# A decoder layer on one core: QKV made with its columns on the partitions and rotated by VectorE, decoding and weight loads placed anew

## The edit

Stage 1 now takes the tokens in four groups of 512. x comes from DRAM with its features on the partitions (`x_cols`, arranged on the host as `ctx_cols` was), and w_qkv's columns are reordered so that a chunk of 256 holds the even columns of 8 heads and then the odd ones. A pair of banks receives even and odd columns by 512 tokens, the weights stationary and x moving; VectorE rotates both with six operations that read the banks and write `rot` and the banks themselves, ScalarE takes the high part, GpSimd the low, and four stores of 256 KB write it, each half of the rows. The values, which keep tokens on the partitions, are made last in each group with x stationary and 256 columns moving. The transposes of x and of the rotated tiles are gone. Six of the eight decodes remain in stage 1, in parts after each pair of banks; the other two stand in stage 3 between the rows of `fold`, and their f is transposed after rows 4 and 6. Loads of the first three units begin after group 0; in the last group four of Wo's rows are loaded, two after each of its pairs 1 and 2, two more after the last pair and two after the values; Wq's eight loads stand two by two between those of units.

```diff
-        CHUNK_BANK = (bank[0], bank[1], bank[2])
-        XPS = (bank[3], bank[4])
-        QPS = (bank[5], bank[6], bank[7])
-        QBLK = ((0, 4), (4, 8), (8, 10))
-        PIECE = (((0, 256, 0), (256, 512, 1)), ((512, 1024, 1),), ((1024, 1280, 1),))
+        PAIR_BANK = ((bank[0], bank[1]), (bank[2], bank[3]))
+        VBANK = (bank[4], bank[5])
+        FBANK = (bank[6], bank[7])
+        ORDER = [(g, c) for g in range(GROUPS) for c in range(PAIRS + 1)]
+        PARTS_OF = {(g, c): ((1, 1, 1, 1, 1, 1), (1, 1, 2, 1, 1, 1), (1, 1, 1, 1, 1, 1), (1, 1, 1, 1, 1, 0))[g][c] for g, c in ORDER}
+        PART_END = dict(zip(ORDER, itertools.accumulate(PARTS_OF[at] for at in ORDER)))
+        DECODED_AT = {b: next(i for i, at in enumerate(ORDER) if PART_END[at] >= 4 * b + 4) for b in range(EARLY)}
+        SPREAD_AT = {b: next(i for i, at in enumerate(ORDER) if PART_END[at] >= 4 * b + 1) for b in range(EARLY)}
+        F_TURN = {ORDER[i + 1]: b for b, i in DECODED_AT.items()}
+        LUT_LOAD = {ORDER[i]: b + 1 for b, i in DECODED_AT.items()}
+        PLANES_LOAD = {ORDER[i + 1]: b + 1 for b, i in SPREAD_AT.items()}
...
+        LATE_PARTS = {1: 1, 2: 2, 3: 2, 4: 2, 5: 1}
+        F_FOLD, LATE_FBANK = {4: BATCH - 2, 6: BATCH - 1}, (bank[7], bank[4])
...
-            load_x(0, 0)
             for kt in range(KT):
-                rows = w_qkv[kt * P:(kt + 1) * P, :]
-                sp.dma_start(w_in[:, kt, KCOLS:ROPE], rows[:, 0:HEADS * HD]).then_inc(w_ld[kt], 16)
-                ends = w_in[:, kt, :].rearrange("p (s c) -> p s c", c=KCOLS)[:, 0:QKV // KCOLS:QKV // KCOLS - 1, :]
-                sp.dma_start(ends, rows[:, HEADS * HD:QKV].rearrange("p (s c) -> p s c", c=KCOLS))\
-                  .then_inc(w_ld[kt], 16)
-                if kt == 1:
-                    load_x(1, 1)
-            sp.dma_start(tab[:, :, :, :], rope.rearrange("(j p) t c -> p j t c", p=P)).then_inc(tab_ld, 16)
-            load_planes(0)
-            load_lut(0)
+                sp.dma_start(w_in[:, 0, kt, :], w_qkv[:, 0, kt, :]).then_inc(xw_ld[kt], 16)
+                load_x(0, kt)
+            for c in range(1, PAIRS + 1):
+                sp.dma_start(w_in[:, c, :, :], w_qkv[:, c, :, :]).then_inc(w_ld[c - 1], 16)
+                if c == 1:
+                    sp.dma_start(tab[:, :, :], rope[:, :, :]).then_inc(tab_ld, 16)
+                    load_planes(0)
+                    load_lut(0)
...
-            def store_q(n):
-
-                for i, (t, ready, count, stored) in enumerate(((qT_hi, qT_hi_ready, 3, qhi_st), (qT_lo, qT_lo_ready, 3, qlo_st))):
-                    wait_alone(sp, ready, count * n + count)
-                    sp.dma_start(qk_scr[i].rearrange("(c p) s -> p c s", p=P)[:, :, bass.ds(n * P, P)],
-                                 t[:, :, :].bitcast(F32)).then_inc(stored, 16)
+
+            def store_pair(g, c):
+
+                n = PAIRS * g + c
+                slot, base = n % 2, KCOLS + CHUNK * c if c < PAIRS - 1 else 0
+                sp.wait_ge(r_lo_ready, n + 1)
+                for i, half, t in ((0, 0, 1), (0, 1, 3), (1, 0, 0), (1, 1, 2)):
+                    rows = qk_scr[i, base:base + CHUNK, g * GROUP:(g + 1) * GROUP].rearrange("(p t) s -> p t s", t=2)
+                    sp.dma_start(rows[:, half, :], rot[:, slot, t, :]).then_inc(r_stored[slot], 16)
+
+            def store_v(g, j):
+
+                sp.wait_ge(v_copied, 2 * g + j + 1)
+                sp.dma_start(v_scr[g * GROUP + j * SEQ:g * GROUP + (j + 1) * SEQ, :].rearrange("(t p) c -> p t c", p=P),
+                             v_st[:, :, :]).then_inc(v_stored, 16)
...
+            def decode_loads(at):
+
+                if at in F_TURN:
+                    store_f(F_TURN[at])
+                if at in PLANES_LOAD:
+                    sp.wait_ge(codes_ready, 2 * PLANES_LOAD[at])
+                    load_planes(PLANES_LOAD[at])
+                if at in LUT_LOAD:
+                    sp.wait_ge(pick_step, PICKS * LUT_LOAD[at])
+                    load_lut(LUT_LOAD[at])
...
+            def load_wq(dts):
+                for dt in dts:
+                    sp.dma_start(wq_in[:, dt, :], wq[dt * P:(dt + 1) * P, :]).then_inc(wq_ld, 16)
+
+            for g in range(GROUPS):
+                for c in range(PAIRS - 1):
+                    decode_loads((g, c))
+                    store_pair(g, c)
+                    if g == GROUPS - 1 and c in (1, 2):
+                        sp.wait_ge(b_done, PAIRS * g + c)
+                        load_wo(range(2 * c + 2, 2 * c + 4))
+                if g < GROUPS - 1:
+                    for kt in range(KT):
+                        load_x(g + 1, kt)
+                decode_loads((g, PAIRS - 1))
+                if g == GROUPS - 1:
+                    store_pair(g, PAIRS - 1)
+                for j in range(2):
+                    store_v(g, j)
+                decode_loads((g, PAIRS))
+                if g < GROUPS - 1:
+                    store_pair(g, PAIRS - 1)
+                if g == 0:
+
+                    sp.wait_ge(r_stored[0], 64 * 3)
+                    sp.wait_ge(r_stored[1], 64 * 2)
+                    sp.wait_ge(v_stored, 32)
+                    for unit in range(3):
+                        load_unit(0, unit, False)
+
+
+            sp.wait_ge(r_ready, PAIRS * GROUPS)
+            load_unit(0, 3, False)
+            sp.wait_ge(b_done, PAIRS * GROUPS)
+            load_wo(range(0, 2))
+            sp.wait_ge(x_used, KT * GROUPS)
+            load_wo(range(2, 4))
...
             load_unit(0, 4)
-            load_wo(range(3, 6))
-            store_f(BATCH - 1)
             load_unit(0, 5)
-            load_wo(range(6, KT))
-            sp.wait_ge(f_stored, 32 * BATCH)
-            sp.wait_ge(qhi_st, 16 * TILES)
-            sp.wait_ge(qlo_st, 16 * TILES)
+            sp.wait_ge(f_stored, 32 * EARLY)
+            for slot in range(2):
+                sp.wait_ge(r_stored[slot], 64 * PAIRS * GROUPS // 2)
+            sp.wait_ge(v_stored, 32 * GROUPS)
             for st in range(2):
-                sp.wait_ge(v_stored[st], 16 * BATCH)
                 load_y1(0, st)
             load_unit(0, 6)
+            load_wq((0, 1))
             load_unit(0, 7)
-            for dt in range(KT):
-                sp.dma_start(wq_in[:, dt, :], wq[dt * P:(dt + 1) * P, :]).then_inc(wq_ld, 16)
-                if dt % 4 == 3:
-                    load_unit(1, dt // 4)
+            load_wq((2, 3))
+            load_unit(1, 0)
+            load_wq((4, 5))
+            load_unit(1, 1)
+            load_wq((6, 7))
...
+            for m in range(2, KT):
+                load_wk(m)
+                if m == 4:
+                    sp.wait_ge(codes_ready, 2 * (BATCH - 1))
+                    load_planes(BATCH - 1)
+                if m == 5:
+                    sp.wait_ge(pick_step, PICKS * (BATCH - 1))
+                    load_lut(BATCH - 1)
+                if m == 6:
+                    store_f(BATCH - 2)
+            sp.wait_ge(pick_step, PICKS * BATCH)
             for t in range(GT):
                 load_x1(0, t)
-            for m in range(2, KT):
-                load_wk(m)
+            store_f(BATCH - 1)
...
-            def turn_q(n, g):
-
-                lo, hi = QBLK[g]
-                pe.wait_ge(turned_ready[g], n + 1)
-                wait(pe, qT_lo_ready, 3 * n + g - 2)
-                for i in range(lo, hi):
-                    mm = nc.tensor.transpose(QPS[g][:, (i - lo) * P:(i - lo + 1) * P], turned[:, i * P:(i + 1) * P], ident[:, :])
-                mm.then_inc(qps_ready[g], 1)
-
-            def turn_f(b, banks=XPS):
+            def turn_f(b, banks=FBANK):
 
                 pe.wait_ge(pick_step, PICKS * b + PICKS)
-                turn(pick[0][:, :].bitcast(F32), banks, fps_ready)
-
-            def stage1_batch(b, first, last):
-                for j in range(2):
-                    n = 2 * b + j
-
-                    def qkv(c, kt):
-                        return product(CHUNK_BANK[c][:, :], xT_hi[:, j, kt, :], xT_lo[:, j, kt, :],
-                                       w_hi[:, kt, c * BANK:(c + 1) * BANK], w_lo[:, kt, c * BANK:(c + 1) * BANK],
-                                       kt == 0, kt == KT - 1)
-
-                    def turn_x():
-
-                        pe.wait_ge(x_ld[1 - j], 16 * b + 16 * (j + 1))
-                        if j == 0 and not first:
-                            pe.wait_ge(f_lo_ready, 2 * b)
-                        turn(x_st[:, 1 - j, :], XPS, xps_ready)
-
-                    pe.wait_ge(xT_lo_ready, n + 1)
-                    if first and j == 0:
-                        for kt in range(KT):
-                            pe.wait_ge(w_lo_ready, kt + 1)
-                            for c in range(3):
-                                mm = qkv(c, kt)
-                                if kt == KT - 1:
-                                    mm.then_inc(qkv_done[c], 1)
-                            if kt == 5:
-                                turn_x()
```

(334 more changed lines are left out.)

193 lines of the change are left out of this document (58 added, 135 removed).

## What the kernel has to compute

```python
def _apply_rope(x):
    ...
    x1 = x[..., 0::2]
    x2 = x[..., 1::2]
    r1 = x1 * cos - x2 * sin
    r2 = x1 * sin + x2 * cos
    return jnp.stack([r1, r2], axis=-1).reshape(x.shape)
...
qkv = x @ w_qkv                      # (8, 256, 1024) @ (1024, 1536)
xq, xk = _apply_rope(xq), _apply_rope(xk)
probs = softmax(where(causal, xq @ xk.T * scale, -inf))
attn = (probs @ values) @ w_o
x = layernorm(x + attn)
Q, K = x @ Wq + bq, ctx @ Wk + bk
x = layernorm(x + softmax(Q @ K.T * scale2) @ ctx)
w_l = take_along_axis(lut4, idx)     # idx: 4 bits from 4 planes
y = where(norm(x) > 64, y_h, x @ w_l.T) + bias
x = layernorm(x + y)
```

## Where the time went without the edit

| | before |
|---|---|
| median of three executions | 1388.21 us |
| the profiled execution, its own time | 1388.76 us |
| its span in the profile | 1387.0 us |
| TensorE busy over the span | 1321.6 us (95%) |
| VectorE busy over the span | 924.8 us (67%) |
| ScalarE, GpSimd busy over the span | 549.7, 543.5 us |
| mean granted clock of TensorE | 0.971 |

### Its profile

The page is one execution under the profiler, slowest core; times in us unless marked ns, Lnnn a source line. Parts: engine busy times, 40 slices in busy tenths (PEclk is TensorE's granted clock), DMA queues, the critical chain, the costliest instruction groups (busy, mean ns, idle before and its releaser), DMA issues.

```text
span 1387.0 us, 25843 instructions
## 1 busy us (share of the span) xinstructions
PE 1321.6 (95%) x8086; PEld 1070.3 (77%) x8086; DVE 924.8 (67%) x2558; ACT 549.7 (40%) x1633; POOL 543.5 (39%) x467
## 2 busy tenths in 40 slices
PE   7799999999679999999999999999999999999998
PEld 6687777787557777777777778788888888788886
DVE  6988888988787888887888422225353534666665
ACT  4222222222677777877777211224242423200000
POOL 1534343434545565556556100043544442222221
PEclk9899999999769999999999999999999999999999
DMA  7334334334793444434343421202424154522222
GB/s 252 91 116 142 120 116 127 96 119 134 223 260 92 128 117 128 129 116 141 117 125 106 159 84 46 76 1 77 167 77 167 62 182 183 203 88 86 83 86 76
DMA packets 161916, 169.84 MB, mean 122 GB/s; under 512 B 35520, under 2 KB 136128, under 8 KB 161856
## 3 DMA queue, kind: packets, MB, share of 16 engines
q1 hardware_dynamic: 161856, 169.07, 38.4%
HBM read 112.40 MB, written 56.62 MB: 122 GB/s over the span
## 4 chain that ended last, share of the span: by engine, by line
PE 67%; issue 13%; DVE 12%; POOL 3%; ACT 1%; SPq 1%; DMA 1%; DVEq 0%; POOLq 0%; ACTq 0%
PE bank L727 13%; PE bank L569 12%; PE bank L571 12%; PE bank L570 12%; PE bank L673 7%; DVE pick L1327 5%; PE bank L660 4%; POOL x2b L1790 3%; PE bank L700 2%; DVE pick L1316 2%; PE bank L704 2%; DVE rot_s L1278 2%; PE bank L578 1%; PE bank L837 1%; DVE qT_lo L1241 1%
## 5 line engine op out<-in xcount | busy, mean ns | idle before, releaser
L1718 POOL TENSOR_TENSOR prob<-prob,rinv 128x512 f32<-128x512 f32 x192 | 206.7, 1077 | 174.8 <-DVE rinv L1386 174.5
L1038 ACT ACTIVATE prob<-bank,nmax 128x256 f32<-128x256 f32 (+1 forms) x512 | 211.3, 427 | 98.1 <-DVE nmax L1378 88.5
L1378 DVE CUSTOM_DVE_ANT_0 bank<-bank,mask 128x256 f32<-128x256 f32 (+1 forms) x512 | 168.8, 380 | 6.2 <-PE bank L660 3.5
L569 PE MATMUL bank<-w_hi,xT_hi 128*128 128x512 f32 x384 | 157.4, 410 | 4.1 <-DVE w_lo L1241 4.1
L571 PE MATMUL bank<-w_hi,xT_lo 128*128 128x512 f32 x384 | 152.7, 398 | 0.0
L570 PE MATMUL bank<-w_lo,xT_hi 128*128 128x512 f32 x384 | 152.2, 396 | 0.0
L1684 POOL TENSOR_TENSOR rot_c<-raw,tab 128x256 f32<-128x256 f32 (+1 forms) x64 | 83.7, 1317 | 166.1 <-ACT raw L969 126.4
L673 PE MATMUL bank<-ident,prob 128*128 128x128 f32 x768 | 129.3, 294 | 8.8 <-POOL prob L1718 8.4
L673 PEld LDWEIGHTS bank<-ident,prob 128*128 128x128 f32 x768 | 89.8, 147 | 44.4 <-issue 18.6
L660 PE MATMUL bank<-k,q 96*128 96x256 f32 (+1 forms) x512 | 108.6, 317 | 7.0 <-DMA vv<-v_scr 5.6
L969 ACT ACTIVATE raw<-bank 128x512 f32<-128x512 f32 (+1 forms) x48 | 25.3, 527 | 221.9 <-PE bank L571 221.7
(11 more groups left out here) (158 smaller groups left out, 3053.3 us busy)
## 6 DMA issues: line engine op xcount, KB each, us to landing
q<-qk_scr SPq DMA_DIRECT2D x192, 128.0 KB, 2.4
x_st<-x_scr SPq DMA_DIRECT2D x32, 512.0 KB, 4.0
qk_scr<-qT_hi SPq DMA_DIRECT2D x16, 640.0 KB, 3.8
qk_scr<-qT_lo SPq DMA_DIRECT2D x16, 640.0 KB, 3.9
x_st<-x SPq DMA_DIRECT2D x16, 512.0 KB, 3.4
f_scr<-pick SPq DMA_DIRECT2D x16, 512.0 KB, 5.1
y<-x SPq DMA_DIRECT2D x16, 512.0 KB, 3.5
x_scr<-y SPq DMA_DIRECT2D x16, 512.0 KB, 2.8
```

Source lines behind the costliest of these rows:

```text
L569: nc.tensor.matmul(o, l_hi, r_hi, start=first, stop=False)
L1038: mm = nc.scalar.activation(prob[:, k % 4, i * keys:(i + 1) * keys], SBANK[pos][:, i * keys:(i + 1) * keys], ACT.Exp, bias=nmax[:, k % 4, ...
L1378: mm = nc.vector.tensor_tensor_reduce(part, part, mask[:, 2 * P - keys:2 * P], 1.0, BIGGEST, ALU.add, ALU.min, nmax[:, k % 4, i:i + 1])
L1718: nc.gpsimd.tensor_tensor(pr, pr, rinv[:, k % 4, 0:n].unsqueeze(2).to_broadcast([P, n, keys]), ALU.mult)\
```

## Measured

The kernel now needs 2.5% less time.

The changed kernel takes 1353.17 us (median of four executions, 1351.39 to 1353.62) against 1388.2 us of the kernel before in the same round: a ratio of 0.9747, 95% interval 0.9730 to 0.9764, or 35 us less.

A forecast was written before the change was run, and what follows sets the result against it. The prediction took TensorE to bound the kernel nearly everywhere. From 1388 us it took 54 for the first stage and 8 for the hand-over, and added 10 for the late decodes: 1336 us, range 1314 to 1360.

The forecast's parts named there:

- the first stage would end near 301 us: Stage 1: TensorE's 284 us plus 17 us idle put its end near 301 us, 54 us earlier.
- TensorE's work was put at 284 us: Stage 1: 223 us for 960 products of 512 columns, 54 for the values, 7 for the remaining transposes of f.
- Idle time was put at 17 us: Stage 1: TensorE's idle time was estimated to fall from 39 us to 17, 9 of it at the start.
- the 288 transposes removed were worth 0.137 us each: Stage 1: removing 160 transposes of rotated tiles and 128 of x takes 39 us off TensorE.
- The gain of the stage was put at 54 us: Stage 1: it would end 54 us earlier, near 301 us, counted from the first 355 us.
- VectorE, put at 259 us: Stage 1: decodes 142 us, rotation 82, splits some 35; below TensorE's 284 but near, so short stalls.
- the two late decodes would give back 10 us: Product of Wq and Wk: two turns delayed about 4 us each, plus their own 2 us, lose 10 us.
- the wait it named: Product of Wq and Wk: 12 us parts of picks delay the two turns of f by about 4 us each.
- the hand-over would gain 8 us: Hand-over to attention: Wo partly loaded and no picks left gain 8 us, since clock and loads stay partly bad.
- The way to slower: Stage 1: two rotation slots or VectorE's queue stretch 20 pairs by 4 us, costing 80 us: 1416 us; slower had chance 0.04.

## Looking back

### Why the prediction was right in direction and too large in size

The forecast was 1336 us, 52 us less than before; the kernel takes 1353 us, 35 us less, inside the range of 1314 to 1360.

The main cause of the measured outcome: the first stage, which makes QKV, rotates it and decodes weights, no longer needs the 288 transposes of x and of rotated tiles and gave two of its eight decodes away, and ends 45.9 us earlier (347.2 to 301.3 us); the product of Wq and Wk, which took on the two decodes, is 17.7 us longer (108.4 to 126.1). The hand-over to attention and its other batches give 6.9, the rest 0.6.

Of the first stage's 45.9 us the transposes account for 16.9 where they alone are put back (285 idle ones, which raised TensorE's busy time by 30.0 us), the two decodes moved out for 26.0 where they alone are moved back, and both together for 32.9. For the kernel as a whole the move of the decodes is nearly a draw: with all eight back in the first stage its span is 1355.3 us against 1351.3. It would be worth more if the two late decodes did not stand in front of a short copy that TensorE needs: with that one copy moved ahead of them the span is 1340.2 us.

With the decodes and the transposes both back the kernel is still 23.6 us shorter than before (1363.4 against 1387.0), 13.0 of it in the first stage and 9.0 in the hand-over. That part belongs to neither, and so to the rest of the change: 512 tokens at a time, rotation straight from the banks, other waits. The 13.0 us are 8.1 of TensorE's idle time (33.7 to 25.6) and 4.9 of its busy time (313.5 to 308.6). No run tells which part of the new form they come from, and some of them may still be the transposes': the idle ones that were put back wait for nothing, whereas those of rotated tiles waited for GpSimd (4.9 us in two waits), and they interrupt the products about 20 times in the first stage, f's among them, against about 46 times before. In the trace before, the first product behind such a run of transposes takes 0.31 us to the next (from 161.94 us) in place of 0.227; for 26 runs that is an estimated 2 us.

- That the first stage would end near 301 us came out: it ended at 301.3. That is in part luck, as two terms were off by 9 us in opposite ways. TensorE's work was put at 284 us and measured 275.3, mostly because the products of the values follow each other at 0.12 us, not at the 0.14 us read from a transpose (384 of them, 8 us). Idle time was put at 17 us and measured 26.0: 5.8 us at the start, where 9 had been put, and 20.2 later, where 8 had been.
- That the 288 transposes removed were worth 0.137 us each, 39 us of TensorE's time, was too much: 285 put back raised its busy time by 30.0 us, 0.105 us each. The 0.137 us is a group's busy time, which holds the tail of each run, where the next product is already under way: eight of them were busy 1.04 us (from 155.21 us, before), and the next product started 0.79 us behind the first. By the Trainium skill (TensorE: Matmul & The Clock Gate, LDWEIGHTS) a load of 128 columns takes about 128 / 1.2 = 107 ns. The 0.105 us agree with it. TensorE's busy time in the stage fell by 38.3 us all the same, and by these prices the transposes of x and of rotated tiles are some 30 of it.
- The gain of the stage was put at 54 us, against an end at 355. The first scores of the kernel before stand at 347.2 us, so 8 us of that 54 lie behind them, in what is here called the hand-over, whose own 8 us were then counted beside them. First stage and hand-over together were put at 62 us and gave 50.9. This is the largest mis-sized term, 11 us.
- That VectorE, put at 259 us, would be near the limit of the first stage, with only short stalls, was half right. It is busy 244.3 us there against TensorE's 275.3. The waits were not all short: 7.6 us for picks behind the last pair of the first group, and 10.0 us for x between the second and the third. With the low part of x put ahead of that of f the second one vanished, the stage lost 12.0 us and the kernel took 1340.7.
- That the two late decodes would give back 10 us in the product of Wq and Wk was right in sign, and the size was 17.7. The step that failed is the wait it named: f, the decoded weights, was to be turned behind its picks, 4 us twice. What stopped TensorE is a bank that holds a short row of sums (2 x 128) and has no second: its copy of 0.27 us stood behind up to 10.5 us of picks on VectorE, 10.8 us in three waits, and the granted clock of the stretch fell from 0.99 to 0.94. With that copy ahead of the picks the stretch took 114.0 us and the kernel 1342.9; the wait that the forecast had named then showed, with 2.9 us in place of 8.
- That the hand-over would gain 8 us because Wo is loaded ahead and no picks are left in it: it gained 5.0. Its granted clock was 0.69 (0.67 before), and with the loads of Wo and Wq back in their old places it was not longer (59.5 against 60.6 us), so loading them ahead was worth nothing that could be measured. A new wait of 7.5 us stands at its head, where the first maxima follow the copies of the values, a store and the last f. No run took it away by itself; with all eight decodes in the first stage the values are copied out before TensorE comes to the first scores, and the waits for ScalarE there are 2.1 us in place of 7.8.
- The way to slower, 4 us more for each of 20 pairs because only two slots hold rotated tiles until they are stored, did not occur: VectorE waited for a rotation store once in the first stage, for 3.6 us.

### What to carry to other kernels

When work moves from one stage to another, list for the receiving stage every short copy that the busy engine makes there for TensorE, and which of their banks have no second: here 10.5 us of picks in front of a copy of 0.27 us, a few times over, cost TensorE 10.8 us of waiting. Cut both traces at the same events and give each stretch one term, so that nothing is counted on both sides of a boundary. Where two engines are about a tenth apart (244 and 275 us busy here), price what is taken off one of them by the waits that remain: here 30 us of TensorE's work were worth 17.

### What the hardware showed that was not expected

In the changed kernel the same 32 operations of VectorE that spread the bits took 11.8 us in the first group of 512 tokens and 4.5 us in the third. VectorE's groups in 22 to 35 us and in 166 to 174 us:

```profile
L1331 DVE TENSOR_SCALAR bits<-planes 128x128 int32<-128x128 int32 x32 | 11.8, 527 | 0.0
```

```profile
L1331 DVE TENSOR_SCALAR bits<-planes 128x128 int32<-128x128 int32 x32 | 4.5, 294 | 0.0
```

In the first stretch GpSimd subtracts w's low parts out of SBUF; in the second it does nothing. The same holds for the leaves of the picks, two at a time, beside GpSimd's work and without it (the timeline):

```profile
52.44 5.62 POOL L1716 TENSOR_TENSOR w_lo<-w_in,w_hi 128x1024 fp32r<-128x1024 f32 x2 [2.65 <-ACT w_hi L1010]
53.08 5.53 DVE L1359 TENSOR_SCALAR pick<-bits,lut_x,lut 128x1024 int32<-128x1024 int32 x2
63.70 1.53 DVE L1359 TENSOR_SCALAR pick<-bits,lut_x,lut 128x1024 int32<-128x1024 int32 x2
```

Meanwhile VectorE's operations that read a bank kept their 0.68 us. That is about 15 us of VectorE in the first group (7.3 for the bits, 4.0 for each of two pairs of leaves), and TensorE's wait of 7.6 us follows it. No run here took GpSimd's subtractions away, so that they are the cause of the slowing, and of the wait, is not shown. The Trainium skill (SBUF — State Buffer, Who interferes with whom) has it that a tensor_scalar in a two-port mode and a GpSimd instruction exclude each other from a shared pair of ports for a whole instruction, and that a VectorE operation with at most one SBUF input and none of these modes is left alone. The trace fits both (5.5 against 1.5 us, and 0.68 us kept), though it doesn't show in which mode an operation ran.

The clock: idle for 10 of 12 us (154 to 166), TensorE was granted 0.57 in that stretch and 0.88 in the 14 us behind it. Elsewhere in the first stage it was granted 1.00, but for 0.83 from 60 to 80 us, around the wait of 7.6 us. When the wait of 10.0 us was gone the stage was 12.0 us shorter, 2.1 of them TensorE's busy time.
